# Scatters in groups of four with a wait behind each group, and one transpose round two slots later

**Trace summary.** How to read it: one execution, slowest core, us unless ns; L and a number is a source line. 1 busy time by engine, 2 the same in 40 slices (tenths; PEclk the granted TensorE clock), 3 DMA queues, 4 the chain that set the end, 5 groups by cost and what they waited for, 6 DMA issues and landing times.

```text
span 1273.7 us, 18375 instructions
## 1 busy us (share of the span) xinstructions
PE 1160.1 (91%) x6564; PEld 729.6 (57%) x6564; DVE 834.9 (66%) x1562; ACT 750.1 (59%) x1385; POOL 390.6 (31%) x436
## 2 busy tenths in 40 slices
PE   4861399998999899999999999999999999999996
PEld 4750288887999555555555455555555555545542
DVE  6620023423554688888788887888888888888870
ACT  5520144554445576666766667666676666666666
POOL 0077400613000555252341614415064240424000
PEclk8785599998999899999999999999999999999999
DMA  8011200254543211202112020220202112021100
GB/s 319 10 50 54 91 1 1 70 170 125 172 141 107 76 47 42 56 14 72 24 45 59 6 55 14 74 58 17 51 6 56 46 47 56 14 51 34 27 5 5
DMA packets 73866, 75.36 MB, mean 59 GB/s; under 512 B 25248, under 2 KB 58912, under 8 KB 73264
## 3 DMA queue, kind: packets, MB, share of 16 engines
q1 hardware_dynamic: 69680, 65.80, 18.8%
q0 software_dynamic: 4096, 8.40, 2.2%
HBM read 30.06 MB, written 18.35 MB: 38 GB/s over the span
## 4 chain that ended last, share of the span: by engine, by line
PE 56%; DVE 6%; DMA 2%; POOL 2%; issue 1%; ACT 0%; POOLq 0%; DVEq 0%; ACTq 0%
PE ps L1378 20%; PE ps L1390 18%; PE ps L1035 16%; DVE neg_half L1102 3%; DMA picked<-answers,slot_i 2%; PE ps L1056 1%; DVE acc L1449 1%; PE ps L1064 1%; DVE pv_sb L1454 1%; PE ps L1061 1%; POOL picked L1296 1%; DVE pre L1131 0%; PE ps L1049 0%; ACT prob L1418 0%; POOL rope L901 0%
## 5 line engine op out<-in xcount | busy, mean ns | idle before, releaser
L1102 DVE TENSOR_REDUCE neg_half<-ps 128x1 f32<-128x512 f32 x1024 | 647.7, 684 | 184.6 <-PE ps L1035 176.4
L1418 ACT ACTIVATE prob<-ps 128x512 f32<-128x512 f32 x1024 | 545.2, 598 | 218.2 <-PE ps L1378 197.8
L1378 PE MATMUL ps<-q_raw,k_mask 128*128 128x512 f32 x1024 | 432.6, 428 | 4.1 <-ACTq L1411 3.9
L1035 PE MATMUL ps<-k_raw,q_mask 128*128 128x512 f32 x1024 | 412.2, 403 | 8.8 <-DMA q_mask<-raw 6.3
L1378 PEld LDWEIGHTS ps<-q_raw,k_mask 128*128 128x128 f32 x1024 | 192.2, 189 | 231.8 <-ACT prob L1418 157.8
L1390 PE MATMUL ps<-prob,v_st 128*32 128x512 f32 x2048 | 272.7, 605 | 0.8 <-ACT prob L1418 0.7
L1035 PEld LDWEIGHTS ps<-k_raw,q_mask 128*128 128x128 f32 x1024 | 194.0, 189 | 48.4 <-DVE neg_half L1102 11.1
L595 ACT ACTIVATE hidden<-ps,w2s 128x512 f32<-128x512 f32 x64 | 43.9, 687 | 132.3 <-PE ps L504 63.7
L595 ACT ACTIVATE hidden<-ps,w 128x512 f32<-128x512 f32 x92 | 62.7, 687 | 85.1 <-PE ps L504 76.8
L521 PE MATMUL ps<-w2s,hidden 128*128 128x128 f32 x512 | 72.7, 283 | 37.2 <-ACT hidden L595 19.1
L521 PEld LDWEIGHTS ps<-w,hidden 128*128 128x128 f32 x736 | 94.8, 192 | 7.5 <-issue 1.4
(11 more groups left out here) (145 smaller groups left out, 1014.6 us busy)
## 6 DMA issues: line engine op xcount, KB each, us to landing
w<-in_w SPq DMA_DIRECT2D x23, 322.0 KB, 3.9
k_mask<-k_raw SPq DMA_DIRECT2D x64, 96.0 KB
slots<-zero SPq DMA_DIRECT2D x4, 1472.0 KB, 11.2
w_raw<-in_w SPq DMA_DIRECT2D x23, 256.0 KB, 2.8
x_tok<-slots SPq DMA_DIRECT2D x23, 256.0 KB, 3.2
answers<-y_tok SPq DMA_DIRECT2D x23, 256.0 KB, 2.3
k_raw<-raw SPq DMA_DIRECT2D x16, 256.0 KB
q_mask<-raw SPq DMA_DIRECT2D x64, 64.0 KB
```

What stands on the lines that cost most here:

```text
L1035: nc.tensor.matmul(max_bank(par, k, lone_bank)[:, :], q_mask[par][:, j, qt * P:(qt + 1) * P], k_raw[par][:, kh * CH:(kh + 1) * CH], start= ...
L1102: nc.vector.tensor_reduce(out=neg_half[par][:, qt, j, kh:kh + 1], in_=max_bank(par, k, lone_bank)[:, :], axis=AX.X, op=ALU.max, negate=True)\
L1378: nc.tensor.matmul(score_bank(n, par, s)[:, :], k_mask[par][:, j, kt * P:(kt + 1) * P], q_raw[par][:, qh * CH:(qh + 1) * CH], start=True, ...
L1418: nc.scalar.activation(prob[s // J % 2][:, j, :], score_bank(n, par, s)[:, :], ACT.Exp, scale=SCALE)\
```

**Timings so far.**

- median of three runs: 1273.17 us
- the profiled execution's own time: 1275.74 us
- its span: 1273.7 us
- mean granted TensorE clock: 0.955 of full speed
- PE busy: 1160.1 us (91%), 6564 matmuls
- PEld busy: 729.6 us (57%)
- DVE busy: 834.9 us (66%)
- ACT busy: 750.1 us (59%)
- POOL busy: 390.6 us (31%)
- the 64 scatters (L458) on POOL: 62.3 us busy
- the 64 gathers (L1296) on POOL: 61.7 us busy

**Reference program.**

```python
xn = layernorm(x)
s  = attention(xn) + lepe(v)           # lepe: depthwise convolution of v over 3 tokens
g  = silu(ffn(xn))
return x + s * g

# attention: 16 heads of 8 features
q, k, v = split(xn @ w_qkv.T + b_qkv)
q, k = rope(elu(q) + 1), rope(elu(k) + 1)
attn = softmax(q @ k.T / sqrt(8)) @ v

# ffn: 2 shared experts for all tokens, 8 routed experts, each token goes to its best 2
mlp(u, g, W1, b1, W2, b2) = gelu(rmsnorm(u, g) @ W1 + b1) @ W2 + b2      # 128 -> 512 -> 128
scores = sigmoid(u @ centroids);  top 2 of 8;  gate = top scores / sum of scores
ffn(u) = u + sum(shared mlps) + sum over the top 2 of gate * routed mlp
```

**Patch.** Two edits. In `experts`, the wait before each scatter is taken out; instead, after every second tile, that is after four scatters, POOL waits until all that have been issued so far have landed. The wait after the last tile takes the place of the two final waits. In `attention`, AT_OUT goes from 5 to 7, so that the "out" round of PE and DVE is written two slots later in their orders; the copy of `pv_sb` stays in slot 3.

```diff
             for t in range(TILES):
                 for k in range(TOPK):
-                    if t > 0:
-                        pool.wait_ge(moved_in[k], 16 * t)
                     nc.gpsimd.indirect_dma_start(out=io["slots"], out_offset=bass.IndirectOffsetOnAxis(
                         ap=keep["slot"][:, k, t:t + 1], axis=0), in_=ffn["xr_all"][:, t, :], in_offset=None)\
                       .then_inc(moved_in[k], 16)
-            for k in range(TOPK):
-                pool.wait_ge(moved_in[k], 16 * TILES)
+                if t % 2 == 1:
+                    for k in range(TOPK):
+                        pool.wait_ge(moved_in[k], 16 * (t + 1))
             pool.wait_ge(hid_full, hids_before(SHARED))
...
-    AT_SHIFT1, AT_QKV, AT_RAW, AT_SHIFT0, AT_OUT = 23, (13, 17), (58, 61), 54, 5
+    AT_SHIFT1, AT_QKV, AT_RAW, AT_SHIFT0, AT_OUT = 23, (13, 17), (58, 61), 54, 7
```

**After the run.** Run time went down by 4.3%.

The changed kernel takes 1215.07 us (median of 4 runs, 1213.41 to 1219.46), beside 1270.21 us for the kernel before in the same series: a ratio of 0.957, 95% interval 0.954 to 0.960. Forecast were 1248 us, with a range from 1222 to 1283. So the direction was right, and the gain, 55 us, is 2.2 times the 25 us of the forecast. What happened is the case to which the prediction gave 0.13: the trouble in the shared experts went altogether.

The account below looks back on a forecast made before the run. Scatters loading something all sequencers share were taken to hold PE in the shared experts, then PE bounds the attention; 18 us from fours plus 7 us from the out round, 25 us, gave 1248 us, range 1222 to 1283.

Parts of the forecast that it names:

- What bounds the kernel: Shared experts, 79.5 to 152.7 us: scatters load something all sequencers share, worked off at 1.41 us each; PE loses 66.5 us.
- The rate of fours: GpSimd's scatters: 6.1 to 6.7 us per four, sixteen in 98 to 107 us, last landing at 160 to 170 us.
- the price named for that case: If PE stopped losing time, it would reach x_tok at 160.3 us and then wait for the chain of scatters.
- What the pause does: Shared experts: pauses let engines on at 40% of pace (17 to 57%), so 49 us lost against 66.5, 18 us gained.
- the free share of each period: Each four: 5.6 us of working off in 6.1 to 6.7 us leaves 0.5 to 1.1 us, 8 to 16%, free.
- spurts at the pauses: Sign for part 1: PE's matmuls from 85 to 166 us come in spurts at the pauses between fours.
- Filling takes longer too, some 20 us: Start of the trouble in the shared experts: filling takes some 20 us from 64.4 instead of 15, since less comes in.
- The rival that held: Shared experts: the trouble goes altogether, pitch being above the working-off rate; 54 to 63 us gained, about 1208 us; chance 0.13.
- Paid in any case: Scatters: 64 x 1.41 us of the shared thing are paid whenever they come, no gain from fours; 1266 us; chance 0.20.
- Held however spaced: Slower rival: engines stay held while scatters run, a burst of four refilling what a pause drains; about 1285 us; chance 0.17.
- Part 2: Attention, out round at slot 7: 11 rounds x 0.59 us plus 0.5 us, 7 us gained, between 0 and 9 us.
- the little stall behind the copy: Attention: the item's first weigh also waits for the copy of pv_sb; 0.06 us of stall remain.

Follow-up runs that it names:

- eights: Changed kernel with one wait for landings behind each eight scatters instead of each four: 1206.5 us, ratio 0.950 to the kernel before.
- bursts of sixteen: Changed kernel with one wait for landings behind each sixteen scatters instead of each four: 1259.0 us, ratio 0.992 to the kernel before.
- the fours alone, slot 5: Changed kernel with the out round put back from slot 7 to slot 5, scatters still in fours: 1223.3 us, ratio 0.963 to the kernel before.
- without waits, slot 7: Changed kernel with no wait between scatters, only one behind all 64: 1267.3 us, ratio 0.998 to the kernel before.
- the out round alone: Kernel before with only the out round moved to slot 7, each scatter still waiting for the one two back: 1262.0 us, ratio 0.994.

**Why the prediction was wrong, and where it was right.**

**What bounds the kernel: right, but the rate holds only while PE is held.** That scatters load something shared, which is worked off at a rate, and that pauses in any form empty it, agrees with all runs. The figure doesn't: beside a full PE a scatter needs 1.5 to 1.6 us, not 1.41. (The 1.41 has a slip, too: 14 scatters before the trouble and 52 in it are two too many; 13 had started at 79.5, so it is 73.2/51 = 1.44.) What is shared stays open.

**The rate of fours: a little low.** Predicted were 6.1 to 6.7 us per four and a last landing at 160 to 170. The group's pause, 2.97 us, lies just beyond the upper bound of 2.89, one of the fifteen pauses was 0.8 us longer than that and four others 0.15 to 0.5, so that fifteen fours took 62.84 to 167.20, 6.96 us each, and the last landing came at 173.31. That the waits on GpSimd cost nothing as long as PE is late was true; PE was no longer late, and 17.4 us of waiting for x_tok came up: the price named for that case.

**What the pause does: this step failed.** It read the free share of each period (8 to 16%) as the share of time in which engines get on, and set their pace at 40%. The runs show something else: PE was busy for all of the 73.20 us, no spurts at the pauses, so its pace there was 100% and not 40. Engines don't need a free share; the reading that fits is that they are held only while the excess of scatters is at a limit. The prediction had the numbers for that. Before, 13 scatters came before the first gap and the 14th as it began, while 17.1/1.41 = 12.1 were worked off, so a limit of some 1 to 2 fits; eights, which reach 1.7 by the same rate and lose next to nothing, put it near 2. A four brings 4 - 3 x 1.26/1.41 = 1.3 at its last start, and the 2.31 to 2.89 us to the next start work off 1.6 to 2.0: it is empty again. "Filling takes longer too, some 20 us" was therefore an error against its own rate: at 1.53 to 1.67 us per scatter nothing fills at all. The 49 us still lost in the sum were 0 in the trace, and 17.4 us of the wait stood against them: 66.5 - 17.4 = 49, and 50.8 measured, instead of 18.

**The rival that held** was worked out at 163 to 173 for PE and 1208 us; it was 176.0 and 1215.1, since the last landing came 3 us after the latest that it allowed. Its chance of 0.13 was small by the prediction's own terms, since they met the one condition that it needed, a pitch above the rate of working off. But the margin was smaller than they say: beside a full PE a scatter needs 1.5 to 1.6 us, and the forecast pitch was 1.53 to 1.67. That the groups came out longer, at a mean of 1.72 us, put the change clear of that edge; that was luck, not part of the forecast.

**The rivals that fell.** "Paid in any case" says that 64 x 1.41 us are lost whenever they come; PE lost nothing of its pace in the changed kernel. The rule of the Trainium skill that stood beside it ("NOTIFIC — the notification-queue block", 7.1 Overflow: three behaviours, one of which stalls the engine), producers held back instead of records lost, would also fit a queue that empties in time, so it doesn't carry that rival; whether this queue is the shared thing, no run here shows, since none compares a kernel with and without its trace records. "Held however spaced" says that a burst refills what a pause drains; with bursts of sixteen it does, with bursts of four or eight it doesn't.

**Part 2: right.** Forecast were 7 us. The attention is 7.7 us shorter in the trace, but 1.15 us of that are item 0, which has no out round and takes 52.4 or 53.5 us in either kind of run (52.38 with the fours alone, slot 5; 53.50 without waits, slot 7). The 11 items without added rows gain 6.2 us, 0.56 each for a forecast of 0.59; most of them take 52.3 to 52.7 us from first score to first score instead of 52.9 to 53.2. The four with added rows gain 0.4 us together, for 0.5. So the round is worth 6.5 us in the trace; the changed kernel against its fours alone gives 6.4. The medians' 8.2 and 8.4 us (the changed kernel against its fours alone, the out round alone against before) are uncertain by several us. Item 2 on PE, beside the earlier trace rows:

```profile
479.23 0.39 PE L1034 MATMUL ps<-k_raw,q_mask 128*128 128x512 f32 x1
479.66 1.06 PE L1389 MATMUL ps<-prob,v_st 128*32 128x512 f32 x8
480.65 0.50 PE L1377 MATMUL ps<-q_raw,k_mask 128*128 128x512 f32 x1
480.99 0.40 PE L1034 MATMUL ps<-k_raw,q_mask 128*128 128x512 f32 x1
481.23 0.60 PE L1060 MATMUL ps<-ident,pv_sb 128*128 128x128 f32 x4
481.58 0.48 PE L1377 MATMUL ps<-q_raw,k_mask 128*128 128x512 f32 x1
```

The transposes follow slot 7's maxima at once. The weighing starts 0.43 us after the maxima before it, 0.10 us more than the 0.33 of the earlier trace rows: this is the little stall behind the copy that the prediction had left over (0.06 us).

**What to carry to other kernels.**

When several engines slow down together with "issue" as the reason, look for a stream of GpSimd's indirect DMAs and compare its pitch with the rate at which it is worked off: slower than the rate it cost nothing here, faster it cost more with every tenth of a us (PE was busy for 87% of the stretch at 1.50 us, 43% at 1.39, 20% at 1.28), so reason with rate and excess, not with a share of time. Take the rate from runs in which the engines are free: the one seen while they are held was too good here. Space such DMAs somewhat wider than the rate (groups of eight here), no further, since from there on each pause lengthens the chain that somebody waits for; near the edge kernels are unsteady (1241 to 1262 us with sixteens), so keep a margin. A consumer of a result on another engine is moved behind the work that needs nothing, and its gain is the stall that the timeline shows, in those items where the waiting engine sets the pace.

**What the runs showed of the hardware.**

- Indirect DMAs of GpSimd at a mean pitch of 1.20 to 1.31 us hold PE to 33 to 92 matmuls in 73.2 us instead of 490, and ACT's busy time to 2.1 to 6.0 us instead of 31.3; at 1.55 us and more hardly anything is lost. The load goes by DMA: half the rows or half the bytes change neither the 1.4 to 1.5 us of working off while PE is held nor the trouble.
- It isn't packets in general. In the changed kernel SP's DMAs send 123 to 198 packets per us from 180 to 240 us, where PE is full, and the scatters 19 per us (32 per 1.72 us), also beside a full PE; in the kernel before 25 per us (32 per 1.28 us) from the scatters held everything. Whether it is the 32 packets of each scatter, their issue by GpSimd or something else stays open: no run changes their number.
- Smaller scatters are hardly cheaper on GpSimd: with half the rows the pitch went from 1.26 to 1.20 us.
- PE's idle time before x_tok brings the granted clock from the upper of its two levels (2.4 GHz) to the lower (1.2 GHz): the mean is 0.61 from 160 to 173 in the changed kernel, and the first four transposes after it, at 176.03, take 1.11 us against 0.60 in the earlier trace rows.
